# Own slot tables for the first and last graphs of a pipelined graph-network kernel, weight preparation moved, and TensorE turning the identity in its waits

## The chip, the cores and the metric

The kernel runs on one core of a Trainium2 chip. The metric is the device time of one execution in microseconds (us). The kernel before took 1310.21 us (median of three runs, 1306.84 to 1310.4).

The engines are called as the profile calls them: PE is TensorE's matmul side and PEld its weight loads, DVE is VectorE, ACT is ScalarE, POOL is GpSimd, SP issues the DMAs. Each has its own instruction stream and works through it in order; they meet only at semaphores.

## The reference, cut to what matters

Sixteen independent graphs of 512 nodes with 128 features, each with a 512x512 weighted adjacency, go through four pre-normalised layers, each with a residual:

```python
h = relu(layernorm(x)); x = x + L0(h, adj)   # prelu(adj @ (h @ W) + bias)
h = relu(layernorm(x)); x = x + L1(h, adj)   # layernorm, (I - s_out*adj*s_in) @ xn, softplus
h = relu(layernorm(x)); x = x + L2(h, adj)   # 8-head attention, + log(adj + 1e-6)
h = relu(layernorm(x)); x = x + L3(h, adj)   # conv17 branch + exp(-distance)*adj messages, GRU
```

L0 and L1 together are the **front** of a graph, L2 is its **attention**, L3 its **tail**.

## The kernel before, in words

One graph's tiles are 128 partitions by 4 blocks. `pipeline` runs 20 iterations; in iteration i, graph i is the *head* (load of x, first norm), i-1 the *front*, i-2 *att*, i-3 the *newest tail* and i-4 the *late* tail (the last gates). Every iteration is walked in 100 slots by each engine's program. The dictionaries `SLOT` and `STEPS` say at which slot a step stands; a tail step at slot 100 or more runs one iteration later. A slot is no time. It only fixes the order in which one engine issues its steps; within a slot the order is attention, head, front, then late and newest tail. One table serves all 16 graphs, so the first and the last graphs keep the order that was laid out for iterations in which five graphs are under way.

The steps that matter below, with the lines of their instructions:

- **Start.** SP loads x (L448), six weight transfers counted by `s_weights`, then adj of graph 0 (L455), then the tail's weights. POOL makes the constants, waits for all of `s_weights` (L516), prepares the weights (L518 to L522), and only then takes the first inverse root (L527, L530). ACT and PE also begin with a wait for `s_weights` (L855, L1025).
- **Front of a graph.** relu of the norm `f_h` (L861), PE turns it (`turn0`, four transposes, L1031), ACT copies it (`hT0`, L895), `seq` = h @ W (L1109), ACT copies it (L898), `agg` = adj @ seq (L1117, 16 products, 32 records), `gcn` and `x1` on DVE, a norm (L618, L622, L527, L530, L628, L861), a second norm whose scaling is on POOL (`scale2`, L554), `turn2`, `xnT` (L916), `uv` (L1128), `u_scaled` (L922), `lap` (L1136), softplus, norm, `turn3`, `qk` (L1149, L1150). Q and K are then split in three bf16 parts (L944, L948), written to DRAM and loaded back in stacked rows by SP (L428, L430, L440). ACT also sums the columns of adj (`colsum`, L904, four steps).
- **Attention.** 16 steps of `max` (PE L1039) and `take` (DVE L635); a turn and split of the maxima that SP copies into q_st; then 16 steps of `scores` (PE L1047), `exp` (ACT L869), `probs` (DVE L659), `use` (PE L1060). `scores` and the tail's distances share the PSUM tile p_exp, so the scores of one graph wait for the `near` of the graph before.
- **Tail.** `outT`, `norm`, `turnY`, `proj`, `x3` (DVE L767), a norm, `turn4`, `conv1`, `conv2` (17 taps of three matmuls, L1198 to L1200), `parts`, `turnE` (L1208), `dist` (L1215), `near` (ACT L993), `mask` (POOL L582), `nmp` (PE L1223), and the GRU gates `gruz`, `grur`, `gruh`, `grun` (L1233), which start when `t_low`, `nmp_low` and `conv_l` are there (POOL L569, L573, L577), `nin` (L830, L834), `new`, `back`, `x4`, store.

Of the kernel before, what the change touches and what calls it, by code (L numbers as in the profile page):

```python
# [74 lines left out]
def due(slot, step):  # L75

    return [k for k, at in enumerate(STEPS[step]) if at == slot]
# [60 lines left out]
def build(nc, x, adj_t, weights, rows, params, conv2, out):  # L138
    ctx = ExitStack()
    with ctx:  # L140
# [28 lines left out]
        one_col = sb("one_col", [P, 1])  # L169
        ident = sb("ident", [P, P])  # L170
# [320 lines left out]
        def _(pool):  # L491
# [24 lines left out]
            pool.wait_ge(s_weights, 16 * N_WEIGHTS)  # L516

            pool.tensor_tensor(w_lap[:, 1, :], w_self[:, :], w_lap[:, 0, :], ALU.add).then_inc(s_wlap, 1)  # L518
            pool.tensor_scalar(wt[:, WQ, :], wt[:, WQ, :], HD ** -0.5, None, ALU.mult).then_inc(s_wq, 1)
            pool.tensor_scalar(bn_tmp[:, :], par[:, BN1V:BN2V + 1:BN2V - BN1V], EPS, None, ALU.add).then_inc(s_bnv, 1)  # L520
            pool.wait_ge(s_bnv, 1)
            pool.tensor_tensor(bn_shift[:, :], bn_tmp[:, :], half_pow[:, 0:2], ALU.pow).then_inc(s_bnv, 1)  # L522
# [9 lines left out]
            def iteration(head, front, att, newest_tail, late):  # L532
                for slot in range(SLOTS):
                    if slot == SLOTS - 1 and is_first(head):
                        set_late_constants()
                    if head and slot == SLOT["rstd0"]:
                        inverse_root(f_var, f_mom, f_rstd, s_fmom, s_fvar, s_frstd, head.count(4, 1),
                                     s_fh, head.count(3))
                    if front:
                        for k, step in enumerate(("rstd1", "rstd2", "rstd3")):  # L540
                            if slot == SLOT[step]:
                                inverse_root(f_var, f_mom, f_rstd, s_fmom, s_fvar, s_frstd, front.count(4, k + 2),
                                             s_fh, front.count(3, min(k + 1, 2)))
                        if slot == SLOT["degpow"]:
# [3 lines left out]
                        if slot == SLOT["scale2"]:  # L548
# [8 lines left out]
                        if slot == SLOT["x2b"]:  # L557
# [5 lines left out]
                    for tail, at in placed(newest_tail, late, slot):  # L563
                        if at == SLOT["rstd4"]:
                            inverse_root(t_var, t_mom, t_rstd, s_tmom, s_tvar, s_trstd, tail.count(1, 1),
                                         s_th, tail.count(1))
                        if at == SLOT["tlow"]:
# [3 lines left out]
                        if at == SLOT["nmplow"]:  # L571
# [3 lines left out]
                        if at == SLOT["xlow"]:  # L575
# [3 lines left out]
                        for t in due(at, "mask"):  # L579
# [9 lines left out]
        def _(dve):  # L589
# [74 lines left out]
            def iteration(head, front, att, newest_tail, late):  # L664
                for slot in range(SLOTS):
# [8 lines left out]
                    if att:  # L674
                        for k in due(slot, "take"):
                            take_max(att, k)
                        for group in range(2):
                            if slot == SLOT[f"splitM{group}"]:
                                split_max(att, group)
                        for k in due(slot, "probs"):  # L680
                            probs(att, k)

                    if head:
                        if slot == SLOT["stats0"]:
                            dve.wait_ge(s_x[head.par], head.loads())
                            norm_stats(x_in[:, head.par], f_stat, f_mom, s_fstat, s_fmom, head.count(4, 1))
                        if slot == SLOT["shift0"]:
                            norm_shift(f_mom, f_rstd, f_shift, s_frstd, s_fshift, head.count(4, 1))

                    if front:  # L690
                        if slot == SLOT["gcn"]:
# [10 lines left out]
                        if slot == SLOT["x1"]:  # L702
# [10 lines left out]
                        if slot == SLOT["degrs"]:  # L713
# [3 lines left out]
                        if slot == SLOT["stats1"]:  # L717
                            dve.wait_ge(s_x1, front.count(1, 1))
                            norm_stats(x1, f_stat, f_mom, s_fstat, s_fmom, front.count(4, 2))
                        if slot == SLOT["shift1"]:  # L720
                            norm_shift(f_mom, f_rstd, f_shift, s_frstd, s_fshift, front.count(4, 2))
                        if slot == SLOT["stats2"]:
                            dve.wait_ge(s_fh, front.count(3, 2))
                            norm_stats(f_h, f_stat, f_mom, s_fstat, s_fmom, front.count(4, 3))
                        if slot == SLOT["softin"]:
# [8 lines left out]
                        if slot == SLOT["x2"]:  # L734
# [7 lines left out]
                        if slot == SLOT["stats3"]:  # L742
                            dve.wait_ge(s_x2, front.count(1, 1))
                            norm_stats(x2, f_stat, f_mom, s_fstat, s_fmom, front.count(4, 4))
                        if slot == SLOT["shift3"]:
                            norm_shift(f_mom, f_rstd, f_shift, s_frstd, s_fshift, front.count(4, 4))

                    for tail, at in placed(newest_tail, late, slot):
                        if at == SLOT["norm"]:
# [13 lines left out]
                        if at == SLOT["x3"]:  # L763
# [5 lines left out]
                        if at == SLOT["stats4"]:  # L769
                            dve.wait_ge(s_x3, tail.count(1, 1))  # L770
                            norm_stats(x3[:, tail.par], t_stat, t_mom, s_tstat, s_tmom, tail.count(1, 1))
                        if at == SLOT["shift4"]:
                            norm_shift(t_mom, t_rstd, t_shift, s_trstd, s_tshift, tail.count(1, 1))
                        if at == SLOT["convsplit"]:
# [3 lines left out]
                        if at == SLOT["emb"]:  # L778
# [5 lines left out]
                        if at == SLOT["parts"]:  # L784
# [36 lines left out]
                        if at == SLOT["xconv"]:  # L821
# [4 lines left out]
                        if at == SLOT["nin"]:  # L826
# [475 lines left out]
```

## Time and profile before

| | |
|---|---|
| median of the runs | 1310.21 us |
| the profiled execution's own time | 1308.36 us |
| its span (first to last instruction) | 1306.6 us |
| PE busy | 1137.8 us, 87% |
| DVE busy | 1030.3 us, 79% |
| ACT busy | 830.2 us, 64% |
| POOL busy | 375.3 us, 29% |
| mean granted TensorE clock | 0.956 |
| ACT: from one column sum to the next; a PSUM copy of 512 columns | 0.61 us; 0.60 us |
| start of the first `max`; of the last tail's nmp products; their end | 77.4; 1277.2; 1281.6 us |
| PE: one tap (three products); one nmp block, clock at 1.00 | 0.70 us; 0.86 us |

The granted clock has two levels here, 1.00 (2.4 GHz) and 0.50 (1.2 GHz). An average over the span hides what differs between the ends and the middle: the first 77 us hold one graph's front alone, the last 60 us one graph's tail, and between them the engines work on several graphs at once. The loads of x start at 81.5, 155.7, 228.0 and 300.7 us; from there on an iteration takes some 72 us.

### The profile page before, as it was taken

The numbers are of one execution on the slowest core, as the hardware profiler recorded it, in microseconds if no ns is written. First come the engines' busy times: TensorE is split into PE (matmuls) and PEld (weight loads), VectorE is DVE, ScalarE is ACT, GpSimd is POOL, SyncE is SP. The second block draws the span as 40 slices with busy tenths as digits, with TensorE's granted clock in tenths as the row PEclk, the third lists the DMA queues.
The fourth block names the chain that finished last, engine by engine and source line by source line (L and its number), as shares of the span: only waits on it lengthen the run. The fifth ranks groups of instructions, "written<-read, shape, count | busy, mean of one in ns | idle before, by whom it ended". The sixth has DMA issues, their size and how long they took to land.

```text
span 1306.6 us, 18680 instructions
## 1 busy us (share of the span) xinstructions
PE 1137.8 (87%) x5952; PEld 677.4 (52%) x5984; DVE 1030.3 (79%) x2443; ACT 830.2 (64%) x1601; POOL 375.3 (29%) x390
## 2 busy tenths in 40 slices
PE   2356899898999999898999999898999999898975
PEld 2233364646555564655556564646555565645353
DVE  1247788998988898988989898998989898987831
ACT  2225668585865768576776768585867767583622
POOL 4202142422414142421514142422414142411102
PEclk9677999999999999989999999999999999998978
DMA  4030402213030402203040402213030403021000
GB/s 125 1 113 1 137 10 73 83 46 101 25 130 10 141 14 75 80 26 121 10 145 10 132 23 74 81 48 99 28 127 10 145 9 122 25 65 49 33 9 9
DMA packets 86578, 83.82 MB, mean 64 GB/s; under 512 B 12240, under 2 KB 70096, under 8 KB 86480
## 3 DMA queue, kind: packets, MB, share of 16 engines
q1 hardware_dynamic: 86480, 82.63, 20.0%
q8 instruction: 48, 0.79, 0.3%
q14 instruction: 50, 0.41, 0.1%
HBM read 65.42 MB, written 16.78 MB: 63 GB/s over the span
## 4 chain that ended last, share of the span: by engine, by line
PE 50%; DVE 33%; ACT 6%; issue 4%; POOL 2%; SPq 2%; DMA 1%; DVEq 0%; POOLq 0%; ACTq 0%; another core or an unknown queue 0%
DVE maxes L635 12%; PE p_out L1060 8%; PE p_exp L1047 8%; PE p_max L1039 4%; PE p_f L1136 4%; PE p_out L1223 4%; PE p_conv L1233 3%; PE p_out L1233 3%; DVE f_stat L618 2%; ACT f_h L861 2%; PE p_conv L1198 2%; PE p_f L1128 2%; PE p_conv L1199 2%; PE p_conv L1200 2%; PE p_f L1031 2%
## 5 line engine op out<-in xcount | busy, mean ns | idle before, releaser
L635 DVE TENSOR_REDUCE maxes<-p_max 128x1 f32<-128x512 f32 x512 | 325.9, 680 | 103.7 <-PE p_max L1039 103.3
L659 DVE SCALAR_TENSOR_TENSOR pr<-adj_T,pr 128x1024 f32<-128x1024 f32 x256 | 321.3, 1280 | 31.6 <-ACT pr L869 30.5
L869 ACT ACTIVATE pr<-p_exp 128x512 f32<-128x512 f32 x512 | 279.0, 602 | 58.0 <-PE p_exp L1047 56.6
L1039 PE MATMUL p_max<-k_st,q_st 96*128 96x512 bf16 x512 | 172.0, 396 | 43.4 <-DVE maxes L635 32.3
L1047 PE MATMUL p_exp<-q_st,k_st 99*128 99x512 bf16 x512 | 162.0, 388 | 4.4 <-ACT pr L869 3.4
L1060 PE MATMUL p_out<-pr,vals 128*32 128x512 f32 x1024 | 135.8, 608 | 1.5 <-DVE pr L659 1.5
L1198 PE MATMUL p_conv<-conv_h,w_conv2h 128*128 128x512 f32 x272 | 130.0, 478 | 3.4 <-DVE conv_l L776 3.4
L1199 PE MATMUL p_conv<-conv_h,w_conv2l 128*128 128x512 f32 x272 | 108.2, 398 | 0.0
L1039 PEld LDWEIGHTS p_max<-k_st,q_st 96*128 96x128 bf16 x512 | 46.6, 100 | 118.7 <-DVE maxes L635 80.8
L1200 PE MATMUL p_conv<-conv_l,w_conv2h 128*128 128x512 f32 x272 | 108.0, 397 | 0.0
L1047 PEld LDWEIGHTS p_exp<-q_st,k_st 99*128 99x128 bf16 x512 | 44.7, 99 | 111.6 <-ACT pr L869 75.0
L527 POOL TENSOR_SCALAR f_var<-f_mom 128x4 f32<-128x4 f32 x64 | 27.3, 426 | 242.5 <-DVE f_mom L622 242.5
L582 POOL TENSOR_TENSOR near<-near,mask_T 128x512 f32<-128x512 f32 x64 | 79.5, 1282 | 25.1 <-ACT near L993 25.1
L527 POOL TENSOR_SCALAR t_var<-t_mom 128x4 f32<-128x4 f32 x16 | 3.7, 229 | 282.4 <-DVE t_mom L622 282.4
L530 POOL TENSOR_TENSOR f_rstd<-f_var,half_pow 128x4 f32<-128x4 f32 x64 | 76.7, 1198 | 9.5 <-POOL f_var L527 1.5
L1117 PE MATMUL p_f<-seq,adj_T 128*128 128x129 f32 x512 | 70.8, 291 | 8.6 <-DMA adj_T<-adj_t 7.6
L1198 PEld LDWEIGHTS p_conv<-conv_h,w_conv2h 128*128 128x128 f32 x272 | 51.9, 191 | 50.3 <-issue 25.4
L560 POOL TENSOR_TENSOR x2b<-x,row 128x512 f32<-128x512 f32 x16 | 20.4, 1275 | 194.7 <-DVE x L741 194.7
L1117 PEld LDWEIGHTS p_f<-seq,adj_T 128*128 128x128 f32 x512 | 67.2, 205 | 15.9 <-issue 14.2
L861 ACT ACTIVATE f_h<-x,f_shift,f_rstd 128x128 f32<-128x128 f32 x128 | 52.7, 484 | 33.6 <-DVE f_shift L628 33.5
L1136 PEld LDWEIGHTS p_f<-u_scaled,adj_T 128*128 128x128 f32 x512 | 68.4, 198 | 9.7 <-ACT u_scaled L922 2.1
L1136 PE MATMUL p_f<-u_scaled,adj_T 128*128 128x128 f32 x512 | 69.7, 282 | 1.7 <-ACT u_scaled L922 1.7
(210 smaller groups left out, 2135.2 us busy)
## 6 DMA issues: line engine op xcount, KB each, us to landing
adj_T<-adj_t SPq DMA_DIRECT2D x16, 1024.0 KB, 5.8
mask_T<-adj_t SPq DMA_DIRECT2D x16, 1024.0 KB, 8.2
q_st<-q_dram SPq DMA_DIRECT2D x192, 64.0 KB, 2.5
k_st<-k_dram SPq DMA_DIRECT2D x192, 64.0 KB, 2.5
q_dram<-q_part SPq DMA_DIRECT2D x48, 128.0 KB, 1.7
k_dram<-k_part SPq DMA_DIRECT2D x48, 128.0 KB, 1.7
x_in<-x SPq DMA_DIRECT2D x16, 256.0 KB, 2.9
out<-x SPq DMA_DIRECT2D x16, 256.0 KB, 2.4
```

The costliest lines, as they stand in the source:

```text
L582: pool.tensor_tensor(near[:, t, :], near[:, t, :], mask_T[:, t, :], ALU.mult).then_inc(s_nm, 1)
L635: dve.tensor_reduce(maxes[:, h, 2 * half + b:2 * half + b + 1], p_max[:, b, :], AX.X, ALU.max).then_inc(s_mx, 1)
L659: dve.scalar_tensor_tensor(out=pr[:, r, :, :], in0=adj_T[:, att.par, t, :].unsqueeze(1).to_broadcast([P, 2, N]), scalar=ADJ_EPS, in1=pr[:, ...
L869: act.activation(pr[:, k % RING, b, :], p_exp[:, b, :], ACT.Exp).then_inc(s_e, 1)
L1039: pe.matmul(p_max[:, b, :], q_st[0:SCORE_ROWS, att.par, h, qb * P:qb * P + P], k_st[0:SCORE_ROWS, att.par, h, :], start=True, stop=True).t ...
L1047: pe.matmul(p_exp[:, b, :], k_st[0:SCORE_ROWS + MAX_ROWS, att.par, h, t * P:t * P + P], q_st[0:SCORE_ROWS + MAX_ROWS, att.par, h, :], star ...
L1060: last = pe.matmul(p_out[HW * j:HW * j + HW, :], vals[:, att.par, t, h, :], pr[:, k % RING, b, :], start=(t == 0), stop=(t == NT - 1), ski ...
L1117: last = pe.matmul(p_f4[:, i, 0:D + 1], adj_T[:, front.par, t, i * P:i * P + P], seq[:, t, :], start=(t == 0), stop=(t == NT - 1))
L1136: last = pe.matmul(p_f[:, 0, i * P:i * P + P], adj_T[:, front.par, t, i * P:i * P + P], u_scaled[:, t, :], start=(t == 0), stop=(t == NT - 1))
L1198: pe.matmul(p_conv[:, :], w_conv2h[:, k, :], conv_h[:, k:k + N], start=(k == 0), stop=False)
L1199: pe.matmul(p_conv[:, :], w_conv2l[:, k, :], conv_h[:, k:k + N], start=False, stop=False)
L1200: mm = pe.matmul(p_conv[:, :], w_conv2h[:, k, :], conv_l[:, k:k + N], start=False, stop=(k == TAPS - 1))
```

## The change

Three parts. **Tables:** `slot_of` and `due` now take the graph and choose among four tables: one for graph 0, one for graph 14, one for graph 15 and the old one for graphs 1 to 13. **Weights:** POOL's preparation of the weights (`set_weights`) goes from ahead of the first norm to slot 99 of iteration 0, ahead of the late constants. ACT no longer begins with the wait for the weights (it comes ahead of `xnT`), and instead does one small Relu at once; PE's wait for `s_wlap` goes to the first graph's `uv`. **Identity:** `keep_clock` makes PE transpose the identity into p_max (result unused): 62 times at the start, and in the first graph's front 4 times ahead of the waits of `seq`, 4 `agg`, 116 `turn2`, 6 `uv`, 10 `lap`, 92 `turn3`, 4 `qk`.

```diff
+FIRST_SLOT = dict(SLOT,
+    tsplit=45, tlow=41, nmplow=96, xlow=111, stats0=99, rstd0=43, shift0=99, relu0=97, turn0=32, hT0=12, seq=32,
+    seqcopy=43, gcn=48, neg=53, x1=48, degpow=29, degrs=69, stats1=50, rstd1=0, shift1=55, relu1=60, stats2=68,
...
+FIRST_STEPS = dict(STEPS,
+    max=(6, 6, 8, 13, 15, 21, 38, 39, 42, 42, 45, 46, 47, 50, 53, 55),
+    take=(2, 5, 5, 5, 8, 11, 14, 21, 32, 33, 41, 43, 51, 52, 54, 57),
+    scores=(45, 46, 51, 52, 56, 71, 72, 72, 74, 76, 83, 88, 91, 94, 97, 99),
+    exp=(55, 58, 61, 65, 66, 66, 70, 70, 74, 77, 79, 81, 82, 86, 88, 88),
...
+    agg=(32, 32, 33, 33),
+    lap=(79, 79, 80, 80),
+    colsum=(2, 7, 17, 22),
...
+NEXT_SLOT = dict(SLOT,
...
+    outT=1, turnY=11, yT=31, proj=23, rstd4=37, shift4=9, relu4=37, turn4=33, hT4=37, conv1=35, conv1relu=37,
+    convsplit=21, emb=21, msg=44, parts=24, turnE=40, copyE=43, nmpT=57, xconv=88, xrelu=78, grur=110,
...
+    conv2=(37, 38, 38, 39, 40, 40, 41, 42, 43, 44, 58, 59, 60, 61, 67, 72, 73),
...
+LAST_SLOT = dict(SLOT,
...
+    parts=124, turnE=42, copyE=54, nmpT=75, xconv=143, xrelu=73, grur=105, gater=98, gruz=105, gruh=106,
+    gateh=112, grun=131, nin=155, nact=159, new=155, back=194, x4=161)
+LAST_STEPS = dict(STEPS,
...
+    conv2=(39, 39, 39, 40, 40, 43, 43, 44, 46, 47, 49, 50, 55, 57, 59, 59, 62),
+    dist=(44, 49),
+    near=(54, 56),
...
+    nmp=(60, 71, 78, 83))
+def slot_of(graph, step):
+
+    table = FIRST_SLOT if graph.c == 0 else LAST_SLOT if graph.c == B - 1 else NEXT_SLOT if graph.c == B - 2 else SLOT
+    return table[step]
...
-            pool.wait_ge(s_weights, 16 * N_WEIGHTS)
...
+            def set_weights():
+                pool.wait_ge(s_weights, 16 * N_WEIGHTS)
+                pool.tensor_tensor(w_lap[:, 1, :], w_self[:, :], w_lap[:, 0, :], ALU.add).then_inc(s_wlap, 1)
...
                     if slot == SLOTS - 1 and is_first(head):
+                        set_weights()
                         set_late_constants()
...
-            act.wait_ge(s_weights, 16 * N_WEIGHTS)
             act.wait_ge(s_const, N_CONST)
+
+            act.activation(act_warm[:, :], one_col[:, :], ACT.Relu)
...
+            def keep_clock(front, count):
+
+                if front is None or is_first(front):
+                    for _ in range(count):
+                        pe.transpose(p_max[:, 0, 0:P], ident[:, :], ident[:, :])
+
+            pe.wait_ge(s_const, N_CONST)
+            keep_clock(None, 62)
             pe.wait_ge(s_weights, 16 * N_WEIGHTS)
-            pe.wait_ge(s_wlap, 1)
-            pe.wait_ge(s_const, N_CONST)
...
+                        if slot == slot_of(front, "turn2"):
+                            keep_clock(front, 116)
                             pe.wait_ge(s_fz, front.count(1, 1))
```

## Rows read from the trace of the kernel before

**Rows 1.** The page: granted TensorE clock in 40 slices of 32.7 us, in tenths.

```profile
PEclk9677999999999999989999999999999999998978
```

**Rows 2.** Chain that ended last, 0 to 82 us: start, duration, what.

```profile
11.55 1.28 ACT L861
...
16.41 2.09 PE p_f L1109 x8
...
19.17 5.85 PE p_f L1117 x32
...
38.83 1.13 PE p_f L1031 x4
...
40.81 3.48 PE p_f L1128 x8
...
46.00 3.85 PE p_f L1136 x32
...
60.79 1.13 PE p_f L1031 x4
...
62.59 2.07 PE p_f L1149 x2
64.67 1.72 PE p_f L1150 x2
...
68.39 0.32 SPq L430
...
81.48 0.40 SPq L448
```

**Rows 3.** Tile adj_T, 0 to 30 us: its load's issue and landing.

```profile
L455 SPq DMA_DIRECT2D adj_T<-adj_t x1: 507/507/507, 4.7 to 4.7; - x1
...
DMA to landing us min/median/max: 7.7/7.7/7.7
```

**Rows 4.** Stretches: length; busy PE, PEld, DVE, ACT, POOL; PEclk; DMA.

```profile
30.18:43.83 13.65, 4.14 (x11) 3.20 (x12) 1.58 (x10) 2.42 (x5) 6.46 (x8) 0.50 0.00 0
...
132.57:136.00 3.43, 3.38 (x8) 1.79 (x9) 3.29 (x11) 2.54 (x6) 1.18 (x2) 0.50 0.02 4
136.00:160.00 24.00, 20.34 (x118) 8.28 (x117) 16.94 (x23) 15.39 (x30) 1.59 (x1) 1.00 0.46 141
```

**Rows 5.** Timeline of PE, 149 to 158 us, clock 1.00.

```profile
152.30 0.60 PE L1031 MATMUL p_f<-ident,f_h 128*128 128x128 f32 x4
...
153.86 1.04 PE L1031 MATMUL p_exp<-ident,o_T 128*128 128x128 f32 x8
```

**Rows 6.** Chain, 90 to 240 us: steps of later graphs.

```profile
92.09 1.15 DVE maxes L635 x2
...
108.40 0.85 PE p_max L1039 x2
...
185.09 1.73 PE p_f L1128 x8
...
207.76 0.86 PE p_f L1149 x2
```

**Rows 7.** Timeline of DVE in two iterations, the same step.

```profile
258.05 0.60 DVE L715 TENSOR_TENSOR deg_rs<-deg_pow,deg_nz 128x8 f32<-128x8 f32 x1
...
402.33 4.28 DVE L715 TENSOR_TENSOR deg_rs<-deg_pow,deg_nz 128x8 f32<-128x8 f32 x1
```

**Rows 8.** Chain, 1090 us to the end.

```profile
1203.34 0.48 PE p_exp L1208 x8
...
1252.52 0.69 DVE x L767
...
1289.41 3.88 PE p_conv L1233 x9
...
1298.63 0.70 DVE h_n L834
```

**Rows 9.** Timeline, 1277 us on: after the last tap of conv2.

```profile
1285.81 0.75 DVE L824 SCALAR_TENSOR_TENSOR xconv_T<-p_conv,bn_scale,t_hT 128x512 f32<-128x512 f32 x1 [18.22 <-PE p_conv L1200]
```

More of the change, by code:

```diff
@@ new lines @@
+NEXT_STEPS = dict(STEPS,
+    max=(0, 2, 4, 7, 15, 28, 32, 40, 42, 43, 45, 46, 47, 49, 53, 57),
+    take=(0, 0, 1, 2, 4, 5, 12, 14, 33, 40, 43, 44, 46, 48, 51, 52),
+    scores=(46, 50, 51, 52, 55, 61, 71, 72, 73, 79, 81, 87, 88, 92, 96, 97),
+    exp=(56, 58, 61, 65, 65, 70, 70, 71, 73, 75, 78, 80, 82, 85, 87, 94),
+    probs=(49, 50, 56, 56, 77, 80, 80, 82, 87, 87, 87, 93, 99, 99, 99, 99),
+    use=(68, 68, 69, 71, 79, 80, 81, 82, 92, 93, 94, 94, 96, 96, 99, 99),
+    qpart=(74, 77, 81),
+    qrest=(78, 86),
+    krest=(78, 91),
+    agg=(20, 24, 24, 25),
+    colsum=(31, 37, 38, 38),
+    conv2=(37, 38, 38, 39, 40, 40, 41, 42, 43, 44, 58, 59, 60, 61, 67, 72, 73),
+    dist=(41, 43),
+    near=(43, 44),
+    mask=(150, 153, 172, 173),
+    nmp=(48, 49, 49, 54))
@@ new lines @@
+LAST_STEPS = dict(STEPS,
+    max=(0, 1, 4, 13, 25, 27, 35, 37, 41, 43, 44, 45, 46, 47, 54, 58),
+    take=(0, 0, 1, 2, 8, 19, 21, 24, 29, 36, 36, 36, 37, 51, 66, 68),
+    scores=(45, 46, 47, 52, 56, 60, 69, 72, 73, 75, 77, 84, 87, 87, 95, 97),
+    exp=(53, 54, 55, 56, 61, 61, 64, 64, 68, 68, 72, 76, 78, 78, 95, 99),
+    probs=(40, 61, 62, 67, 72, 75, 77, 80, 80, 81, 94, 98, 98, 99, 99, 99),
+    use=(63, 67, 69, 69, 76, 81, 83, 86, 89, 90, 91, 94, 95, 95, 99, 99),
+    qpart=(73, 74, 79),
+    kpart=(73, 77, 85),
+    qrest=(74, 82),
+    krest=(80, 86),
+    agg=(23, 23, 25, 29),
+    colsum=(34, 39, 40, 40),
+    conv2=(39, 39, 39, 40, 40, 43, 43, 44, 46, 47, 49, 50, 55, 57, 59, 59, 62),
+    dist=(44, 49),
+    near=(54, 56),
+    mask=(157, 159, 167, 169),
+    nmp=(60, 71, 78, 83))
@@ L986, in iteration @@
                             act.activation(dr_T[:, :], p_exp[:, 1, 0:N // 2].bitcast(BF16), ACT.Copy).then_inc(s_dc, 1)
-                        for half in due(at, "near"):
+                        for half in due(at, "near", tail):
                             act.wait_ge(s_dp, tail.count(2, half + 1))
@@ L1071, in iteration @@
                     if att:
-                        for k in due(slot, "max"):
+                        for k in due(slot, "max", att):
                             if k % 8 == 0:
@@ L1210, in iteration @@
                             last.then_inc(s_dT, 1)
-                        for half in due(at, "dist"):
+                        for half in due(at, "dist", tail):
                             pe.wait_ge(s_dc, tail.count(1, 1))
@@ L1217, in iteration @@
                             last.then_inc(s_dp, 1)
-                        for t in due(at, "nmp"):
+                        for t in due(at, "nmp", tail):
                             pe.wait_ge(s_nm, tail.count(NT, t + 1))
```

232 lines of the change are left out of this document (133 added, 99 removed).

## The prediction, as put on record

> **What bounds the kernel now.** I read the granted clock in 40 slices first [rows 1]. It is at nine tenths or more in the middle and at six to eight tenths in slices 2 to 4 and in the last three. The middle, graphs 1 to 13, runs off the old table and the diff leaves it alone, so I cost nothing there. What can move lies in four places: the first front (0 to 77 us), the iteration after it, the iteration in which graph 15 has its attention (1177 to 1243 us), and the last tail (1243 us to the end).
>
> The chain of waits in the first front [rows 2] is a single file: every engine waits for the one before. It holds ACT's table load at 11.55 (1.28), behind a first norm that stood behind the weights, and PE work in short bursts between long waits. The stretches [rows 4] say what the waits do to PE: from 30.18 to 43.83 the clock was at half (0.50). Before about 23 us the profile has no record of the clock and prints 1.00; the durations (2.09 for `seq`, 5.85 for `agg`, against 3.85 for the equally large `lap`) are those of the lower level, 1.2 GHz [rows 2].
>
> **First front, up to `agg`.** Before, `agg` starts at 19.17. Without the weights ahead of the root and the table load on the path, the relu that ended at 14.6 (11.55 + 1.28 and four tiles) ends before 10. But the new table puts two column sums ahead of ACT's copy `hT0`, and the first waits for adj. adj is issued at 4.7 and lands 7.7 later, at 12.4 [rows 3]; SP's order is unchanged, so that stays. Two sums at about 0.61 put the copy at 13.7 to 14.3, `seq` at half its old 2.09 to 15.5, its copy (0.6) to 16.1: `agg` starts at 16.15, **-3.0**. Queued behind that ACT wait is only this copy, and PE waits for it. At the upper level `agg` takes as long as `lap`, 3.85 to 3.9 [rows 2]: **-2.0**. Bounds of the two: 0 if PE stays at the lower level and arrives late, -5.5 if the sums hide too.
>
> **The turned identity.** At the upper level eight transposes take 1.04 and four 0.60 [rows 5], so one more costs 0.11; at the lower level twice that, 0.21. The 62 at the start begin at 1.5; if the clock rises 3 to 7 us into them, they end between 10 and 12, ahead of 13.7. The 116 cost 12.8 against a wait of 13.8 (from the end of `agg`, 25.02, to 38.83 [rows 2]), the 92 cost 10.1 against 10.9 (from the end of `lap`, 49.85, to 60.79). They cost nothing as long as the clock is up, with 1.0 and 0.8 us to spare; at the lower level they are late by 10.7 and 8.6. Whether transposes hold the clock up is the unknown. The nearest row: PE had 3.38 of 3.43 us busy from 132.57 to 136.00, the first third of it four transposes, and the clock rose right then [rows 4]. That mixes them with products, so it leans to yes and shows no more.
>
> The Trainium skill speaks against it: "TensorE: Matmul & The Clock Gate", Part 4, says that the full clock does not engage for transposes, because they do not count as PE-busy in the same way. By that rule the rival on transposes below would come true and the kernel would be about where it was; the row above leans the other way, and no run here has transposes alone.
>
> **Rest of the first front**, at the upper level: `turn2` 1.13 to 0.6 [rows 2, 5], -0.5; `uv` 3.48 to 1.73 [rows 2, 6], -1.7; `turn3` (60.79) the same, -0.5; `qk` 2.07 and 1.72 to 0.86 each [rows 2, 6], -1.9 with its first wait, and -0.2 on the first rest product. `lap` was fast already. Together **-4.8** (0 to -4.8). POOL's weights and late constants now run from about 7.6 to 21, still before the next root at 24; nothing of the front is queued behind them. The third k part now stands behind relu0 (four tiles, 1.6) and the v copy (0.6). SP waits for it, but gets to it only seven DMAs after the second part, at 0.48 each (26 more are issued from 68.39 to 81.48 [rows 2]), so it hides with a few tenths to spare. So the first max comes **9.8** earlier than 77.4.
>
> **Iteration 2** (graph 0's attention, graph 1's front). The take of step 5, 1.15 between `agg` and `gcn` [rows 6], goes behind `gcn`: -1.3 with its switch. One exp pair fewer stands before the last k part: -1.2. One pair of scores (0.85, as the max pair at 108.40 [rows 6]) moves ahead of `uv`: +0.9. **-1.6**, between +2 (the new order makes the front wait for the attention) and -6 (every pair of takes and scores leaves the chain).
>
> **Iteration 17.** `turnE` stood behind eight taps and began at 1203.34 [rows 8]; now behind six, and a tap is three products of 0.23. -1.4, and the second distance and the `near` behind it follow sooner: **-2.0**, between 0 and -8. What comes after is a stretch at nine tenths of the clock and more [rows 1], full of PE work that is only reordered; it gives nothing.
>
> **Last tail.** `x3` (1252.52 [rows 8]) stood on DVE behind three steps of the previous graph's new state, 0.7 each like `h_n` [rows 8]; the projection was there for two of them, and now it goes first: -1.4. Then the taps. Before, six of 17 stood behind `nmp`, so the convolution's result came at 1285.81 [rows 9], and relu, POOL's `conv_l` and the gates followed (1289.41 [rows 8]). Now all stand ahead of the last three nmp products. Walking PE's order at 0.70 a tap and 0.86 a nmp product: `turnE` behind five taps at 1269.9 instead of eight at 1272, last tap at 1280.8, last nmp at 1283.1 (later than before, which no longer matters), copies to 1284.5, nmp_low to 1285.8, gates at 1286.0: -3.4. What is late next is POOL's nmp_low, no longer its conv_l. The gates then run in the order r, z, h, n, so r's tanh hides under z: from start to `h_n` (1298.63 [rows 8]) 7.0 instead of 9.2 if the clock holds over the shorter wait, 8.6 if not; I take -1.5. **-6.3**, between -2 and -8.5.
>
> Sum: -9.8 - 1.6 - 2.0 - 6.3 = -19.7, of which 9.9 outside the first front. The profiled execution took 1308.36, so 1288.7; the median of the runs was 1.85 above it, 1290.5. Between the two: **1289.5**.
>
> **An unknown that the diff doesn't touch.** deg_rs on DVE takes 0.60 in most iterations and 4.28 in two of them, while POOL is in its four mask products [rows 7]; those two iterations are 4 to 6 us longer. A new phase of the middle may have none or four of them: -10 to +10, most likely the same.
>
> **The rivals.**
>
> *The order at the ends gives nothing* (waits move elsewhere; only the front gains). For: DVE's takes (1.15 a pair [rows 6], 16 pairs) may set iterations 2 and 17 whatever the order. Against: the last tail is a single file too [rows 8, 9]. 1308.4 - 9.8 + 0.9 for the median = 1299.5. 10 in 100.
>
> *Transposes don't hold the clock.* Then the 62 end at 14.8, `agg` at 25.4; real products have raised the clock, it falls some 5 us after them (25.02 to 30.18 [rows 2, 4]), and of the 116 transposes 44 run fast and 72 at 0.21: 20.1 us, 6.4 late; the 92 by 4.5, the small groups by 1.3. +12.2 at the start with nothing gained there, against -9.9 elsewhere: 1310.7, with the median's share 1311.5. 18 in 100.
>
> *Slower: the whole fill at half rate.* The same place; if the clock never rises before `turn2`, 10.7 + 8.6 + 1.5 = +20.8, against -9.9: 1320. It decides from a fill that overruns its waits by more than 9.9 + 3.9. 4 in 100.
>
> *More than forecast*: tables of iterations 2 and 17 reach their lower bounds or the long deg_rs vanish: about 1277. 8 in 100.
>
> *The forecast*: 60 in 100, its own range 1280 to 1297.
>
> **Numbers.** 0.3% is 3.9 us, about what a measurement of this kernel can tell from no change. Faster by more (below 1306.3): the forecast, the ends' rival, the larger gain, and a quarter of the clock's, 0.82. Within: half of the clock's, 0.09. Slower: its last quarter and the half-rate case, 0.09. The range takes in the larger gain and the nearer half of the clock rival, 1277 to 1310.
>
> **What would show it.** The chain should have `agg` at 16 to 17 and 3.9 long; the clock at 1.00 from some 8 us to the first max; the first max at 67 to 68; the gates of graph 15 some 6 us nearer to the last tail's start. If the transposes are 0.21 apart anywhere past 10 us and `turn2` or `turn3` waits for nothing but PE's own queue, the clock step is wrong. If the first front is right and the total isn't, the loads of x in the middle, 72 us apart before, show whether the middle moved.

## The result, and the profile after

The changed kernel took 1294.38 us (median of 17 runs, 1286.42 to 1304.46) against 1303.98 us for the kernel before on the same chips (17 runs): ratio 0.9921, 95% interval 0.9899 to 0.9942, so about 10 us faster. The forecast was 1289.5 us, 20 us faster than the 1310.21 us of the first three runs. The profiled execution has a span of 1294.8 us against 1306.6. Where the 11.75 us between the two profiles lie is best seen by cutting both at the same events: the first `take` of a graph, the last copy of o_T, the start of the last store. The two columns on the right are the same two kernels with deg_rs moved to POOL, which is explained below.

| stage, us | before | after | forecast | before, deg_rs on POOL | after, deg_rs on POOL |
|---|---|---|---|---|---|
| start to first take | 78.08 | 70.82 | -9.8 | 78.27 | 69.67 |
| iteration 2 (to graph 1's first take) | 74.20 | 73.98 | -1.6 | 74.25 | 73.58 |
| middle (to graph 13's first take) | 876.30 | 878.05 | 0 | 867.16 | 869.45 |
| iteration 15 (to graph 14's) | 72.41 | 76.37 | 0 | 72.53 | 74.39 |
| iteration 16 (to graph 15's) | 73.42 | 73.69 | 0 | 74.52 | 74.00 |
| iteration 17 (to the last copy of o_T) | 68.12 | 65.23 | -2.0 | 69.66 | 65.15 |
| last tail (to the last store) | 61.26 | 53.90 | -6.3 | 61.11 | 54.14 |
| sum | 1303.79 | 1292.04 | -19.7 | 1297.50 | 1280.38 |

The granted clock in 40 slices, which answers to [rows 1]:

```profile
PEclk9967999999999999999999999999999999998989
```

The second slice (32 to 65 us) has risen from 6 to 9. The third and fourth (65 to 129 us), mostly the second iteration, now read 6 and 7 where they read 7 and 7. The chain of waits in the first front, which answers to [rows 2] and [rows 3] (start, duration, what):

```profile
4.69 8.38 DMA adj_T<-adj_t
13.09 1.33 ACT soft L993 x4
14.42 0.49 ACT f_hT L984
14.96 1.77 PE p_f L1207 x8
16.73 0.85 PE p_max L1120 x4
17.58 4.32 PE p_f L1216 x32
...
35.71 0.67 PE p_f L1128 x4
...
37.30 2.01 PE p_f L1231 x8
...
41.01 3.85 PE p_f L1240 x32
...
55.81 0.67 PE p_f L1128 x4
...
57.15 1.13 PE p_f L1255 x2
58.27 0.87 PE p_f L1256 x2
```

It now begins with adj's load, which was nowhere on the old chain: the load takes 8.38 us, two column sums (`soft`) follow it on ACT, and only then comes the copy `f_hT` for which `seq` (L1207) waits. `uv` (L1231) takes 2.01 instead of 3.48 us, the turns 0.67 instead of 1.13. The timeline of PE around the turned identity, and the stretches, which answer to [rows 4, 5]:

```profile
1.51 8.71 PE L1120 MATMUL p_max<-ident 128*128 128x128 f32 x62 [1.51 <-POOL ident L584]
...
21.72 12.83 PE L1120 MATMUL p_max<-ident 128*128 128x128 f32 x116
...
44.68 10.21 PE L1120 MATMUL p_max<-ident 128*128 128x128 f32 x92
```

```profile
22.00:44.00 22.00, 19.94 (x169) 18.96 (x168) 5.10 (x24) 4.68 (x11) 7.29 (x9) 1.00 0.00 1
44.00:66.00 22.00, 16.95 (x127) 13.95 (x126) 12.65 (x34) 10.77 (x20) 3.76 (x5) 1.00 0.17 54
66.50:83.60 17.10, 12.01 (x37) 6.62 (x38) 6.45 (x10) 3.27 (x10) 0.00 (x0) 0.50 0.46 144
```

116 identities in 12.83 us and 92 in 10.21 are 0.11 us each, as at 2.4 GHz in [rows 5], and the clock is 1.00 for 44 us. Of the first 62, which PE runs with nothing else beside them, the first 16 start 0.21 us apart and the rest 0.11: PE reached the upper rate on transposes alone. PE stood idle for 2.69 us after the third k part and the v product, and from 66.5 us the clock was at half for 17.1 us. The last tail, chain of waits, which answers to [rows 8, 9] (x L855 is x3; the POOLq row is POOL at `nmp_low`, 1277.11 to 1278.37):

```profile
1246.52 0.70 DVE x L855
...
1273.37 0.76 DVE xconv_T L912
...
1275.57 1.26 POOL conv_l L665
...
1277.07 1.31 POOLq L226
1278.47 3.79 PE p_out L1339 x9
1282.25 2.10 PE p_conv L1339 x9
...
1286.88 0.70 DVE h_n L922
```

From the last o_T copy (1242.53 before, 1238.14 after), xconv starts 35.2 us later instead of 43.3, the gates 40.3 instead of 46.9. The new waits of iteration 15, on ACT (with the idle time before, and its releaser):

```profile
1033.42 0.63 ACT L993 ACTIVATE soft<-adj_T 128x512 bf16<-128x512 f32 x1 [1.88 <-DMA adj_T<-adj_t]
...
1034.05 0.58 ACT L987 ACTIVATE seq<-p_f 128x512 f32<-128x512 f32 x1
```

and on PE:

```profile
1034.68 1.16 PE L1216 MATMUL p_f<-seq,adj_T 128*128 128x129 f32 x8 [2.30 <-ACT seq L987]
```

Graph 14's first column sum waits for adj, the copy of seq stands behind it although its input has been ready since 1031.5, and PE stands still for 2.30 us; at 1035.91 the clock falls for 3.4 us. Last, DVE and POOL in two iterations, which answers to [rows 7] (DVE, then POOL):

```profile
763.29 0.60 DVE L803 TENSOR_TENSOR deg_rs<-deg_pow,deg_nz 128x8 f32<-128x8 f32 x1
...
835.46 4.28 DVE L803 TENSOR_TENSOR deg_rs<-deg_pow,deg_nz 128x8 f32<-128x8 f32 x1
```

```profile
762.60 4.97 POOL L670 TENSOR_TENSOR near<-near,mask_T 128x512 f32<-128x512 f32 x4
...
834.75 4.96 POOL L670 TENSOR_TENSOR near<-near,mask_T 128x512 f32<-128x512 f32 x4
```

The short deg_rs ends at 763.89, when the first of POOL's four mask products ends (762.60 + 1.28); the long one at 839.74, when the last ends (834.75 + 4.96 = 839.71). The kernel after had three long ones in its profile, the kernel before two.

### The profile page after: what moved, and what is told of

The parts are those of the page before. It is cut to its first block, busy times and chain, and to the rows that moved or that the text cites. A ratio compares the mean times of both kernels' runs of the same rounds, so it can differ in the third digit from the quotient of the medians.

```text
span 1294.8 us, 19277 instructions
## 1 busy us (share of the span) xinstructions
PE 1166.7 (90%) x6250; PEld 706.7 (55%) x6282; DVE 1035.3 (80%) x2443; ACT 829.3 (64%) x1602; POOL 377.9 (29%) x390
## 4 chain that ended last, share of the span: by engine, by line
PE 51%; DVE 32%; ACT 7%; issue 4%; SPq 3%; DMA 2%; POOL 1%; DVEq 0%; POOLq 0%; another core or an unknown queue 0%; ACTq 0%
DVE maxes L723 11%; PE p_exp L1144 8%; PE p_out L1157 8%; PE p_max L1136 4%; PE p_f L1240 4%; PE p_out L1329 4%; PE p_conv L1339 3%; PE p_out L1339 3%; PE p_conv L1304 2%; SPq L527 2%; DVE f_stat L706 2%; ACT f_h L950 2%; PE p_conv L1306 2%; PE p_conv L1305 2%; DMA adj_T<-adj_t 2%
## 5 line engine op out<-in xcount | busy, mean ns | idle before, releaser
L747 DVE SCALAR_TENSOR_TENSOR pr<-adj_T,pr 128x1024 f32<-128x1024 f32 x256 | 320.9, 1279 | 28.3 <-ACT pr L958 26.6
L1157 PE MATMUL p_out<-pr,vals 128*32 128x512 f32 x1024 | 140.4, 604 | 1.7 <-DVE pr L747 1.6
L670 POOL TENSOR_TENSOR near<-near,mask_T 128x512 f32<-128x512 f32 x64 | 79.6, 1279 | 22.4 <-ACT near L1084 22.3
```

What stands on the lines that cost most here:

```text
L670: pool.tensor_tensor(near[:, t, :], near[:, t, :], mask_T[:, t, :], ALU.mult).then_inc(s_nm, 1)
L747: dve.scalar_tensor_tensor(out=pr[:, r, :, :], in0=adj_T[:, att.par, t, :].unsqueeze(1).to_broadcast([P, 2, N]), scalar=ADJ_EPS, in1=pr[:, ...
L1157: last = pe.matmul(p_out[HW * j:HW * j + HW, :], vals[:, att.par, t, h, :], pr[:, k % RING, b, :], start=(t == 0), stop=(t == NT - 1), ski ...
```

## The experiments

Each was timed beside the kernel before on its chip. The medians of the kernel before were 1311.0, 1307.9 and 1316.4 us for the three groups of four (e1 to e4, e5 to e8, e9 to e12), and 1304.0 beside the changed kernel, which was not timed again in any group. Across groups neither times nor ratios can be trusted to a few us: e11, whose last tail is 9.2 us longer than the changed kernel's, is 7.8 us slower by its time, but faster by its ratio. Whole times are compared within a group below; across groups, only stages of the profiles are.

| run | median, us | ratio to before, 95% | first take, us |
|---|---|---|---|
| e1 no identities | 1294.46 | 0.9894 (0.9828 to 0.9959) | 77.47 |
| e2 identities alone | 1294.91 | 0.9890 (0.9823 to 0.9957) | 71.44 |
| e3 old front of graph 14 | 1292.80 | 0.9891 (0.9814 to 0.9969) | 70.62 |
| e4 one column sum of graph 14 | 1286.76 | 0.9836 (0.9772 to 0.9899) | 69.33 |
| e5 deg_rs on POOL, after | 1285.82 | 0.9841 (0.9795 to 0.9887) | 69.67 |
| e6 deg_rs on POOL, before | 1299.32 | 0.9941 (0.9910 to 0.9971) | 78.27 |
| e7 first column sums | 1281.25 | 0.9812 (0.9757 to 0.9868) | 66.24 |
| e8 e7 and identities ahead of first max | 1286.50 | 0.9836 (0.9787 to 0.9886) | 71.09 |
| e9 e7 and deg_rs on POOL | 1280.03 | 0.9728 (0.9683 to 0.9772) | 66.34 |
| e10 e9 and identities in iteration 2 | 1274.08 | 0.9695 (0.9651 to 0.9738) | 68.50 |
| e11 old taps of graph 15 | 1302.13 | 0.9881 (0.9815 to 0.9946) | 67.84 |
| e12 old attention of graph 0 | 1292.42 | 0.9818 (0.9756 to 0.9876) | 68.18 |

**e1, no identities.**

```diff
-                    for _ in range(count):
+                    for _ in range(0):
```

> The changed kernel with every count of turned identities at 0. Theory (the turned identities hold PE's clock up): seq, uv, turn2, turn3 and qk run at half clock again; agg starts a little earlier than 17.58 us (4 identities fewer ahead of it, 0.85) but takes 5.9 instead of 4.32, uv 3.5 instead of 2.01, turn2 and turn3 1.1 instead of 0.67, qk about 1.9 longer; the first take comes at 75 to 76 instead of 70.82 and the run is 4 to 5 us longer than the changed kernel. Rival (transposes don't raise the clock, the gain of the first front is that of weights and order): the granted clock and those durations don't differ from the changed kernel's, and the first take comes at 70 to 71.

The first take came at 77.47 us. The chain of waits:

```profile
14.85 2.09 PE p_f L1207 x8
...
17.61 6.41 PE p_f L1216 x32
...
37.86 1.13 PE p_f L1128 x4
...
39.90 3.74 PE p_f L1231 x8
...
64.01 1.72 PE p_f L1256 x2
```

Every duration of PE in the first front is back at that of [rows 2] or a little above it. So it was the identities that raised the clock, and they are worth 6.65 us up to the first take. New order and weights alone moved it by 0.6 us (78.08 to 77.47). Less of it is left further on: from the first take to that of graph 2 e1 needed 141.1 us and the changed kernel 146.0, so at graph 2's take the two are 1.8 us apart (218.6 and 216.8). The expected loss of 4 to 5 us in the whole time was not seen either: the median is 1294.46 from four runs, although the profiled one has two iterations in which deg_rs was held, among them 83.6 us for iteration 15. Whole times show the identities' worth only from the other side, in e2.

**e2, identities alone** in the kernel before, with the same eight counts.

```diff
+            pe.wait_ge(s_const, N_CONST)
+            keep_clock(None, 62)
             pe.wait_ge(s_weights, 16 * N_WEIGHTS)
             pe.wait_ge(s_wlap, 1)
-            pe.wait_ge(s_const, N_CONST)
```

> The kernel before with nothing but the turned identities (62, 4, 4, 116, 6, 10, 92, 4) put in; old tables, old place of the weights. Theory: seq and agg start as late as before (17.1 and 19.2), 7 us after the 62 identities end, so the clock is down again and agg stays near 5.8; from the 116 on the clock is up: turn2 0.6, uv 2.0, turn3 0.6, qk 1.9 shorter. First take at 73 to 74 instead of 78.08, the run 4 to 5 us shorter than before. Rival (the identities only fill and cost): first take at 78 or later, up to 95 if they run at half rate.

```profile
16.44 1.91 PE p_f L1117 x8
...
19.02 3.87 PE p_f L1126 x32
...
36.68 0.67 PE p_f L1038 x4
...
38.21 2.01 PE p_f L1139 x8
```

71.44 us, within 0.6 us of the full change, from the identities alone. One detail of the expectation failed: `agg` ran in 3.87 us, although the 62 had ended long before; the clock was at half from 14.77 to 18.18, while the turn, the two groups of four identities and `seq` followed each other closely, and was up again when `agg` began at 19.02. At graph 2's take e2 is 7.7 us ahead of the kernel before (216.7 against 224.4), and its median is 1294.91 against 1310.99 us.

**e3, the front of graph 14 from the old table.**

```diff
+for step in ("turn0 hT0 seq seqcopy gcn neg x1 degpow degrs stats1 rstd1 shift1 relu1 stats2 rstd2 scale2 turn2 xnT uv vcopy uscale softin soft x2 x2b stats3 rstd3 shift3 relu3 turn3 hT3 qk v vcopy3").split():
+    NEXT_SLOT[step] = SLOT[step]
+for step in ("qpart kpart qrest krest agg lap colsum").split():
+    NEXT_STEPS[step] = STEPS[step]
```

> The changed kernel, with graph 14's front steps (iteration 15) back at the slots of the old table; its attention and tail steps stay in the new one. Theory (the new table puts front 14's aggregation and column sum too early, where they wait for an adj that isn't there): iteration 15, take to take, is 72 to 73 us instead of 76.4, and the run is about 4 us shorter than the changed kernel. Rival (the 4 us come from the head's or the attention's side of iteration 15): it stays at 76.

Iteration 15 took 75.8 us, but with a deg_rs of 4.28 us in it, which the changed kernel's did not have (1.23). Less the 3.7 us of that, it fits 72; by itself it settles nothing.

**e4, one number:**

```diff
-    colsum=(31, 37, 38, 38),
+    colsum=(35, 37, 38, 38),
```

> The changed kernel, with graph 14's first column sum moved from slot 31 to slot 35, so that on ACT it stands behind the copy of seq instead of ahead of it; nothing else. Theory (the column sum, which waits for adj, holds back the copy and so the aggregation and PE's clock): iteration 15 loses 2 to 4 us of its 76.4. Rival (the aggregation's own early place in PE's order costs it, since it waits for the same adj): the copy is done before adj lands and the aggregation starts at most 0.7 us sooner; iteration 15 stays above 75.5.

ACT and PE in iteration 15:

```profile
1017.41 0.60 ACT L987 ACTIVATE seq<-p_f 128x512 f32<-128x512 f32 x1
1018.37 0.63 ACT L993 ACTIVATE soft<-adj_T 128x512 bf16<-128x512 f32 x1 [0.36 <-DMA adj_T<-adj_t]
```

```profile
1018.48 1.13 PE L1216 MATMUL p_f<-seq,adj_T 128*128 128x129 f32 x8 [0.22 <-DMA adj_T<-adj_t]
```

The copy is done before adj lands, PE waits 0.22 us instead of 2.30, the clock doesn't fall, and iteration 15 takes 73.0 us instead of 76.4. The load happened to land 1.0 us earlier here (9.5 us after the take instead of 10.6). The pair e5 and e9, which also differ in this number, puts it with the landings 0.4 us apart and no fall of the clock: 74.4 and 72.9. So up to 1.5 us is the column sum, and the remaining 1.9 us of the 3.4 go with the earlier load and the fall of the clock; the runs don't part these two. The other kernels of the new table fit: the five with the column sum at 35 (e4, e7 to e10) took 72.9 to 73.4 us, the five with it at 31 took 76.4 (after), 74.4 (e5), 75.9 (e12), 83.6 (e1) and 82.2 (e11), the last two with a deg_rs of 4.78 us in it.

**e5 and e6, deg_rs on POOL** in the kernel after and in the kernel before.

```diff
                             pool.tensor_tensor(deg_pow[:, :], deg_floor[:, :], half_pow[:, :], ALU.pow
                                                ).then_inc(s_dpow, 1)
+                            pool.wait_ge(s_dpow, front.count(1, 1))
+                            pool.tensor_tensor(deg_rs[:, :, :].rearrange("p a t -> p (a t)"), deg_pow[:, :],
+                                               deg_nz[:, :], ALU.mult).then_inc(s_drs, 1)
...
-                        if slot == slot_of(front, "degrs"):
-                            dve.wait_ge(s_dpow, front.count(1, 1))
-                            dve.tensor_tensor(deg_rs[:, :, :].rearrange("p a t -> p (a t)"), deg_pow[:, :],
-                                              deg_nz[:, :], ALU.mult).then_inc(s_drs, 1)
...
                         if slot == slot_of(front, "softin"):
+                            dve.wait_ge(s_drs, front.count(1, 1))
```

> The changed kernel with the small product deg_rs = deg_pow * deg_nz moved from DVE to POOL, right behind the power, so ahead of POOL's mask products. Theory (DVE's deg_rs lands among the mask products and is held for one of them, 0.60 us, or for all four, 4.28 us; which of the two is a matter of nanoseconds): no iteration of the middle is longer than 73 us, the three of 75 to 77 us become 72, and the run takes about 1283 to 1288 with a narrower spread than the changed kernel's 1286 to 1304. Rival (another DVE operation meets the same mask products next): iterations of 75 to 77 us are still there, with a long one of another line in each, and the median stays at 1290 to 1294.

> The kernel before with the same move of deg_rs to POOL and nothing else, so that it and the changed kernel with that move show what the change is worth without the stalls. Theory: it loses its two iterations of 77 and 78 us, so 6 to 10 us; the change on top of it is worth the sum of the first front, graph 15's iterations and the last tail less iteration 15, -7.5 - 2.9 - 7.4 + 4.0 = -13.8 us. Rival (the change itself slows the middle): the difference of the two stays at 10 us or less, and the middle iterations differ by more than 0.3 us each.

The iterations of 75 us and more are gone in both; the longest of the middle are 74.6 (e5, with a fall of the clock at 153.6) and 73.2 us (e6), and iteration 15 of e5 is 74.4, so the expected 73 and 72 were missed there. The spread of the times was 18.0 us over 17 runs of the kernel after and is 6.8 over 6 of e5; it was 14.9 over 17 runs of the kernel before and is 10.6 over 12 of e6. On one chip the change is worth 1285.82 against 1299.32, -13.5 us, and 17.1 us between the two profiles, by the two right columns of the table. Beside the kernel before of the same group (1307.94 us) e6 is 8.6 us faster, so the stalls cost that kernel about as much as the 6 to 10 us expected. What they cost the kernel after was not timed within one group; in the profiles it is 8.6 us of the middle (878.05 to 869.45) against 9.1 for the kernel before (876.30 to 867.16), so about the same. Whether the stalls hid part of the gain stays open: 13.5 us (e6 to e5) against 9.6 (before to after), each known to about 3 us.

**e7, the first graph's column sums behind the copies,** and graph 14's as in e4.

```diff
-    colsum=(2, 7, 17, 22),
+    colsum=(43, 43, 44, 44),
...
-    colsum=(31, 37, 38, 38),
+    colsum=(35, 37, 38, 38),
```

> The changed kernel with two moves of column sums and nothing else: graph 14's first from slot 31 to 35 as in the run before, and the first graph's four from slots 2, 7, 17, 22 to 43, 43, 44, 44, behind the copies hT0 and seq on ACT. Theory (in the first front too, a column sum that waits for adj stood ahead of the copy that seq waits for): hT0 at 10.7 to 11.7 instead of 14.33, seq right behind, agg starts when adj is there and its four identities are through, at 13.5 to 15 instead of 16.8 to 17.6, and the first take comes 2 to 3 us earlier, at 66.5 to 68. Rival (agg waits for adj and what is gained is little): agg at 16 or later, first take at 69 or later.

`hT0` starts at 11.15, `agg` at 13.65 and 3.85 long, the first take at 66.24 us, 3.1 us before that of e4, which differs in nothing else. The profiled run had four deg_rs of 4.3 us and took 1294.12; the others were 1276.4 to 1282.7. With deg_rs on POOL as well (e9) the chain of waits starts:

```profile
1.51 9.07 PE p_max L1120 x62
10.59 0.45 PE p_f L1128 x4
11.06 0.60 ACT f_hT L984
...
11.71 1.17 PE p_f L1207 x8
12.90 0.61 ACT seq L987
...
13.55 3.87 PE p_f L1216 x32
```

Now the 62 identities themselves are on it, and adj's load no longer: in e7 to e10 it lands between 12.1 and 13.3, and agg starts at 13.25 to 13.75.

**e8, 24 identities ahead of the second graph's turn0 and 36 ahead of the first max,** on e7.

```diff
+                            if k == 0 and is_first(att):
+                                keep_clock(None, 36)
...
                         if slot == slot_of(front, "turn0"):
+                            if is_first(att):
+                                keep_clock(None, 24)
```

> The kernel of the first-graph column sums, and on top of it 24 turned identities ahead of the second graph's turn0 and 36 ahead of the first max, where PE waits 2.7 and 4 us for DVE and for the loads of q and k. Theory (the clock falls at 66 because PE stands idle there, and the slow 17 us that follow are paid in agg, 5.7 instead of 3.85, and in the pairs of max and take, 1.40 apart instead of 1.15): clock 1.00 from there on, iteration 2 shorter by 2 to 4 us than 73.7. Rival (DVE's takes and the loads set iteration 2, so PE's rate doesn't matter; or the sparse max pairs let the clock fall again anyway): iteration 2 stays within 1 us of 73.7.

```profile
60.64 5.38 PE L1120 MATMUL p_max<-ident 128*128 128x128 f32 x24 [2.67 <-DVE w_grul L701]
...
66.66 4.09 PE L1120 MATMUL p_max<-ident 128*128 128x128 f32 x36
```

The clock had fallen at 59.8, before the 24 began, so they took 0.22 us each and overran: the first take came 4.85 us later than in e7, iteration 2 was 3.8 us shorter, and graph 1's first take came 1.1 us later (139.6 against 138.5). A miss, and it shows what an overrun at half rate looks like.

**e9, e7 and deg_rs on POOL together** (the diffs of e7 and e5).

> The kernel with the moved column sums of the first graph and of graph 14, and deg_rs moved to POOL as well. Theory (the two are independent): first take at 66 to 67, iteration 15 below 73, no iteration of the middle above 73 but for the clock's part of iteration 3, and a median of 1275 to 1279, below every kernel so far, with a spread under 8 us. Rival (the move of deg_rs costs something that the stalls hid, as iterations 3 and 15 of the earlier run with it, 74.6 and 74.4, hint): 1280 to 1284.

1280.03 us, ratio 0.9728; the first theory's parts hold (66.34, iteration 15 at 72.9), its time is 1 us outside the expected 1275 to 1279 and at the edge of the rival's 1280 to 1284, and one iteration of the middle had 74.3 us with a fall of the clock at 296. The rival is not ruled out.

**e10, identities in three waits of iteration 2,** on e9.

```diff
-            def keep_clock(front, count):
+            def keep_clock(front, count, into=p_max[:, 0, 0:P]):
...
-                        pe.transpose(p_max[:, 0, 0:P], ident[:, :], ident[:, :])
+                        pe.transpose(into, ident[:, :], ident[:, :])
...
+                            if is_first(att):
+                                keep_clock(None, {0: 16, 6: 34}.get(k, 0), p_conv[:, 0:P])
...
+                                if is_first(att) and group == 0:
+                                    keep_clock(None, 18, p_conv[:, 0:P])
```

> That kernel, and turned identities in three waits of iteration 2: 16 ahead of the first max, 34 ahead of the seventh (PE waited 4.63 us there for DVE's takes), 18 ahead of the first turn of the maxima (2.47 us). They are written to p_conv, which is free then. Theory (between 81 and 101 us the clock is at half because of those waits, and uv, turn2 and the max pairs are on the chain): the clock stays up, uv takes 2.0 instead of 3.6, and the take of graph 1 comes 2 to 3 us earlier than without. Rival (16 at half rate already overrun their wait, and the sparse max pairs let the clock fall anyway): no gain, or up to 1.5 us later.

A stretch of 17 us in iteration 2 (length; busy PE, PEld, DVE, ACT, POOL; granted clock; DMA), first of e10, then of e9:

```profile
81.30:98.30 17.00, 11.79 (x84) 8.68 (x84) 12.49 (x39) 2.63 (x6) 6.90 (x9) 1.00 0.01 1
```

```profile
84.00:101.00 17.00, 11.63 (x27) 5.12 (x28) 9.43 (x25) 5.17 (x9) 7.37 (x9) 0.51 0.01 2
```

The clock stays up, but nothing is gained: the first take comes 2.2 us later than in e9 (68.50 against 66.34), graph 1's 1.8 us later where 2 to 3 us earlier were expected, and graph 2's at 211.18 against 210.66 us. Yet this is the fastest kernel of all, 1274.08 us (1272.8 to 1278.0), ratio 0.9695. Its profile is 3.5 us ahead of e9's behind graph 2's take, where the two kernels are alike, and all of that lies in iterations 4 to 14, where e9 had the 74.3 us; why stays open, and the two intervals overlap.

**e11, graph 15's taps and nmp products from the old table.**

```diff
+for step in ("conv2 nmp").split():
+    LAST_STEPS[step] = STEPS[step]
```

> The changed kernel, with graph 15's taps of the convolution and its nmp products back at the old slots (six taps behind the nmp products), the rest of its table new. Theory (the last tail gained because all taps now stand ahead of the last nmp products): xconv comes 4 to 6 us later after the last copy of o_T than the changed kernel's 35.2, the gates start 3 to 5 us later than its 40.3, and the last tail is 3 to 5 us longer than its 53.9. Rival (the tail gained from x3 and from the order of the gates): xconv within 1 us of 35.2 or the tail within 1 us of 53.9.

xconv came 43.0 us after the o_T copy (35.2 after the change), the gates 47.8 (40.3), the tail took 63.1 us (53.9). On ACT:

```profile
1280.51 0.72 ACT L1096 ACTIVATE conv_h<-xconv_T,bn_shift 128x512 fp32r<-128x512 f32 x1 [10.36 <-DVE xconv_T L916]
...
1282.23 0.58 ACT L1093 ACTIVATE nmp_high<-p_out 128x512 fp32r<-128x512 f32 x1
```

The rival is out: the place of the taps carries part of the tail's gain. How much of the 7.4 us is its is not shown, since all three came out above what was expected (7.8, 7.4 and 9.2 us), and the tail is even longer than that of the kernel before (61.3). This mixture has costs that the kernel before had not: nmp_high stands behind the relu of xconv, and the clock is at half for 6.8 us from the gates' start where there it was 3.4.

**e12, graph 0's attention from the old table.**

```diff
+for step in ("turnM0 splitM0 turnM1 splitM1 outcopy0 outcopy1").split():
+    FIRST_SLOT[step] = SLOT[step]
+for step in ("max take scores exp probs use").split():
+    FIRST_STEPS[step] = STEPS[step]
```

> The changed kernel, with graph 0's attention steps (max, take, scores, exp, probs, use, the turns and splits of the maxima and the output copies) back at the old slots, the rest of its table new. Theory (as forecast, the new order in iteration 2 puts the second graph's front ahead of takes and scores): from the first take to the take of graph 2 it needs 1 to 3 us more than the changed kernel's 146.0. Rival (iteration 2 is set by the sum of DVE's work and by the clock, so the order gives nothing): within 1 us of 146.0, or shorter.

From the first take to that of graph 2 it needed 140.05 us. Eight kernels that run the new order there, without identities in iteration 2, needed 141.1 (e1), 143.1 (e7), 143.9 (e11), 144.2 (e4), 144.3 (e9), 146.0 (after), 147.1 (e3) and 148.2 us (e5); the old order needed 146.3 (before), 146.2 (e6) and 145.3 (e2). The expected loss without the new order was not seen, and e12 is 1.1 us below the lowest of the new. With 7 us between kernels of the same order, one profile of each shows neither a gain nor a loss of the order; it would have to be timed on top of e9.

## Why the prediction was right or wrong

The direction was right, and three of the four places; the size was half of the forecast, or two thirds with deg_rs on POOL in both kernels. That the time came within 5 us of 1289.5 is partly luck: the kernel before measured 6.2 us less beside the changed one than the 1310.21 us the forecast was built on. Of the 8 us that the profile is short of 19.7, iteration 15 holds 4.0, the first front 2.5, the rest of the middle 1.8, iteration 2 1.4 and iteration 16 0.3, less what iteration 17 and the tail gave more than forecast.

**The turned identity: right, up to the first take.** Forecast were 6.8 us (2.0 in `agg`, 4.8 behind it); e1 and e2 give 6.65 and 6.64 from the two sides. At graph 2's take it is 1.8 by e1 and 7.7 by e2, and why these differ is not shown. The rival by which transposes don't hold the clock is wrong on this chip: 0.11 us each, a clock of 1.00 over 44 us, and the rise within the first 62. By that, the statement of the Trainium skill, "TensorE: Matmul & The Clock Gate", Part 4, that the full clock doesn't engage for transposes, doesn't hold here; the measurement decides.

**`agg` starts 3.0 us earlier: the step that failed in the first front.** It started 1.6 us earlier (19.17 to 17.58), and without the identities only 0.6 us of that reached the first take (e1). The forecast saw the two column sums ahead of hT0 and priced them, but took adj's load as 7.7 us long, its old duration, when nothing had waited for it. It was 8.38, and it is not a constant: kernels with the same first front had it land at 13.07 to 13.24 (after, e3, e4, e5) and at 11.5 to 11.9 (e11, e12). In e12:

```profile
4.70 7.20 DMA adj_T<-adj_t
```

With it the first take of one and the same front goes from 67.84 to 70.82 us; the forecast, 68.3, lies in that. The second half is what stood idle: PE had nothing from 11.1 to 14.96, so the clock fell at 15.32 for 3.4 us, `seq` and the four identities ran slow, and `agg` took 4.32 us instead of 3.85. e4 and e5 had the same wait but no fall at that place. The 62 identities ended at 10.2, as worked out; what was not asked is what holds the clock after them. So of the forecast -3.0 and -2.0 came -1.6 and -1.5. The four column sums behind the copies mend it: the first take comes 3.1 us earlier from e4 to e7, 3.3 from e5 to e9, and 4.6 from the changed kernel to e7.

**Rest of the first front, -4.8.** From the end of `agg` to the first take: 53.1 before, 48.9 after, -4.1. Right; the missing 0.7 is in the sizes taken from rows of later graphs: `uv` took 2.01 instead of 1.73, each turn 0.67 instead of 0.6, the first of `qk` 1.13 instead of 0.86. The identities cost nothing: from `agg` to `turn2`, from `uv` to `lap` and from `lap` to `turn3` it is as long as before.

**Iteration 2, -1.6: wrong.** It was -0.2, and to graph 2's take nothing can be told (e12). The forecast summed single steps along one chain, and no run shows that chain to set the iteration. e10 raised the clock for 17 slow us and e8 shortened the iteration by 3.8 us, but both paid it with a later first take, so what sets it stays open.

**The middle at nothing, iteration 15 included: the costliest miss.** The forecast left graph 14's table unpriced and gave no reason: iteration 15 stands in none of its four places. In the diff it stands: `colsum` at 31 ahead of `seqcopy` at 35, the same pattern as in the first front, where the forecast did see it. It cost 1.5 to 3.4 us (e5 with e9, and e4), and in e1 and e11, where a held deg_rs came on top, the iteration took 10 to 11 us more than the 72.4 of the kernel before. Iterations 3 to 14 took 1.8 us more. deg_rs, named as the unknown with ±10 us, is not what makes the difference: three long iterations instead of two, but 10.6 us above 72.2 in all against 10.2, and with deg_rs on POOL in both kernels 2.3 us remain, in one iteration of 74.6 us with a fall of the clock (e5).

**Iteration 17, -2.0:** -2.9, and -4.5 between e6 and e5. Right, a little small: from graph 15's first take `turnE` came 1.7 us earlier (1.4 forecast).

**Last tail, -6.3:** -7.4. x3 came 1.6 us earlier (1.4 forecast). The gates started 6.5 us earlier relative to the o_T copy, 4.9 beyond x3's 1.6, where 3.4 were forecast: the walk reordered the taps of the kernel before and took each moved one at 0.70 us, while in the kernel before the first four of them ran at 1.28 us, at half clock, and in the kernel after all but the first at 0.70. From the gates' start to h_n it was 8.4 us, not 7.0: PE waited 2.56 us for nmp_low, as forecast, and the clock fell at 1278.25, so `r` ran at half. Both cases stood in the forecast (7.0 or 8.6).

**Signs and one reading.** Of the signs named, the gates (6 us nearer) and the transposes (0.11 us apart past 10 us) came; `agg` at 16 to 17, the clock at 1.00 from 8 us on and the first max at 67 to 68 did not: 17.4, a fall at 15.32, and 70.1. The row of the clock was read as low in its last three slices; they are 9, 7 and 8.

## What to carry to other kernels

Ask of every step that is moved ahead of a transfer-bound wait what stands behind it on its own engine: twice here one small sum that waits for a load held the copy that needed no load, and moving it behind that copy was worth 3.1 to 3.3 us in the first front and 1.5 to 3.4 in iteration 15. A load that was hidden has no measured price; once it is on the chain its scatter is yours (6.8 to 8.6 us from issue to landing for the first adj here). Filling PE's waits paid where the filler ended before the wait did; where the clock was already down (e8) it took twice as long and delayed what it should serve. And follow a gain past the stage it was made for: of the 6.65 us at the first take e1 finds 1.8 at graph 2's.

## What the runs showed of the hardware

A small DVE product of two SBUF inputs, 128x8, can be held for as long as POOL works through a row of 128x512 products: 0.17 us when POOL is quiet (graph 0 and 1), 0.60 when it gets in behind the first of four, 4.28 when it has to wait for all. Where it starts in POOL's row doesn't tell which: in e3 it took 4.27 to 4.28 us when it started 704, 705 and 712 ns after POOL's row had, and 0.59 to 0.60 us at 703, 709 and 712 ns. What decides it is not shown. The Trainium skill, "VectorE: DVE Perf Modes", section "Two Vector instructions with no wait between them", says that of two SBUF inputs one is read through an interface shared with GpSimd; the traces agree with that. That moving the product to POOL takes the stalls away is shown; the way the two engines take turns is not.

Transposes of the identity raised the granted rate by themselves: in the changed kernel the first 16 of the 62 start 0.21 us apart and the rest 0.11, with nothing else on PE; in e9 it is the first 20, in e2 the first 14.

Kernels with the same code in a stretch have a fall of the clock there or don't: e3 and the changed kernel at 15 us, e4 and e5 not. One profile can't tell a change of 1 to 2 us in a stage from that, and in the two iterations behind the first take not even one of 5 us.
